# Cross-attention of a decoder layer on Trainium2: value products, output copies and output transposes one head step later

## The chip, the cores and the metric

The kernel runs on one core of one Trainium2 chip. The metric is the device time of one execution in microseconds (us). The core has five engines with a program each: TensorE (PE: matmuls and transposes; PEld in the profile is its weight loads), VectorE (DVE), ScalarE (ACT), GpSimd (POOL) and SyncE (SP, which issues DMAs). They run at the same time and wait for each other by semaphores only; each takes its own instructions in the order in which they were written.

## The reference, cut to what matters

The layer is self-attention, cross-attention and a mixture of eight experts, each behind a layer norm and with a residual, on `x` of 16 batches x 256 tokens x 128. The change touches the cross-attention alone:

```python
def _L0_xattn_ref(x, mem, Wq, Wkv, Wout, bout):     # x (16, 256, 128), mem (16, 64, 128)
    h, d = 16, 8                                    # heads, width of one
    q = x @ Wq
    k, v = jnp.split(jnp.concatenate((mem, x), axis=1) @ Wkv, 2, axis=-1)   # 320 keys
    q, k, v = (to_heads(t) for t in (q, k, v))
    dots = jnp.einsum('bhid,bhjd->bhij', q, k) * d ** -0.5
    dots = jnp.where(j_idx > i_idx + 64, -jnp.inf, dots)
    out = jnp.einsum('bhij,bhjd->bhid', jax.nn.softmax(dots, axis=-1), v)
    return out.transpose(0, 2, 1, 3).reshape(b, n, dim) @ Wout + bout
```

After it, `x + _L0_ffn_ref(_layernorm(x), ...)` picks two experts of eight for each token. The router of that step is computed inside the cross-attention stage, for two finished batches at a time.

## The kernel before

The kernel has three stages in time: self-attention (to about 540 us of the span), cross-attention (about 570 to 990 us), and the experts (from about 1020 us). Class `Cross` is the middle one. It handles the 16 batches one after the other, and in each batch the 16 heads in 16 *head steps* (h = 0 to 15). Four heads are a *unit* (u = 0 to 3); a batch has four. Two batches make one *round* (`par` 0 and 1). From the second round on (`routed`) the odd batch also carries the router's work for the two batches before. Of the 16 batches, six (b = 3, 5, ..., 13) are routed and prepare a next batch; nine (b = 0, 1, 2, 4, ..., 14) prepare a next batch and are not routed; b = 15 is routed and prepares none. The text calls them routed and plain batches.

What a head goes through:

- *Scores*, queries in the partitions, two heads at a time (`scores_products` and `scores_mask`, into banks 0 and 1). VectorE reduces them to the negated maximum of each query (`dve_max`, L764 and L765), in one pair of banks, so the next pair of scores waits for this pair's reductions. They run six heads ahead of the step: the even step h makes the scores of heads h+6 and h+7.
- *Shift*: once a unit's four maxima are there, VectorE writes them into two rows of the queries (`dve_shift`, L774 and L775), TensorE transposes these (`pe_shift`, L782), VectorE copies the result out (`dve_shifted`, L789).
- *Keys*: the scores again, but with keys in the partitions and the maximum subtracted (`keys_products` L754, `keys_mask` L804), one head ahead of the step, in two banks that take turns: keys(h+1) wait for the exponential of head h-1.
- *Exponential* of head h in step h on ScalarE (`act_exp`, L826).
- *Values*: for a whole unit 24 small products of the exponentials with the values (`pe_values`, L837), into bank O. ScalarE copies O out after every second unit (`act_output`, L845), TensorE transposes that (`pe_output`, L856), VectorE divides by the sums (`dve_output`, L867 and L869).

The order around the change is written out by hand, one function for each engine: `pe_round`, `dve_round` and `act_round` go through the steps and issue each piece of work at a fixed step. An even step of TensorE is `pe_both` (keys of one head and scores of two, interleaved), an odd one `pe_keys` alone: it makes no scores. In a step, `pe_front` comes after these and *ahead of* `pe_values`, `pe_output` and `pe_shift`:

```python
if h % 2 == 0 and scores[0] < self.k.B:
    self.pe_both(pe, keys, scores)
elif keys[0] < self.k.B:
    self.pe_keys(pe, *keys)
...
    self.pe_front(pe, b + 1, 1 - par, h)
...
if h % 4 == 0:
    self.pe_values(pe, *self.unit(b, par, h // 4 - 1))
```

The *front* work prepares the next batch while this one's heads run. Its steps: ScalarE splits the projected keys, values and queries (`act_front` with j = 1 and 2, L714 to L721); VectorE takes the low parts (`dve_front` in steps 3 and 4, L637 and L642); TensorE transposes the keys in step 5 (`pe_front` j = 5, L685, which waits for `lo_ready`, the end of L642); ScalarE copies them in steps 5 and 6 (L726, x_KT); TensorE transposes the queries in step 7 (L693), ScalarE copies them (L730, x_QT). The *early* work of the batch after that is in steps 7 to 13: layer norm, transposes (L653, L654), their copy (L701, x_XThi) and its low part (L626), and the projections (`pe_front` j = -3, L666) at the end of step 13, behind the shift. The *tail* of a batch (L877, L881, L886, L893) is in steps 7 to 10. The router adds transposes of TensorE in step 6 (L225), their copy on ScalarE in step 7 (L261, r_x), logits in step 8 (L231) and ranks in step 14.

Of the kernel before, what the change touches and what calls it, by code (L numbers as in the profile page):

```python
# [79 lines left out]
def bc(ap, axis, n):  # L80

    ap = ap.unsqueeze(axis)
    shape = list(ap.shape)
    shape[axis] = n
    return ap.broadcast_to(shape)
# [421 lines left out]
class Cross:  # L507
# [194 lines left out]

    def act_front(self, act, b, par, j, first=False):
        k = self.k
        if j in (1, 2):
            ready = self.kv01_ready if j == 1 else self.kvq_ready
            act.wait_ge(ready.sem, ready.value(b, 1))
            if j == 1 and not first:
                act.wait_ge(self.pv_done.sem, self.pv_done.value(b - 1, 0))
            for c in (0, 1) if j == 1 else (2,):  # L710
                n = P if c < 2 else self.KEYS - 2 * P
                kv = (self.Y[:, c * 256:(c + 1) * 256] if c < 2 else self.X[:, 0:256])[0:n]
                kh = lambda lo: kv[:, lo:lo + P].rearrange("p (h d) -> p h d", h=self.HEADS)
                act.activation(self.KS[0:n, c, :, 0:16].rearrange("p h (t d) -> p h t d", t=2), bc(kh(0), 2, 2),  # L714
                               ACT.Copy, scale=1 / WS)
                last = act.activation(self.V32[0:n, par, c, :, 0:8], kh(P), ACT.Copy, scale=1 / WS)
            if j == 2:
                for s in range(2):
                    q = self.X[:, 256 + s * P:256 + (s + 1) * P].rearrange("p (h d) -> p h d", h=self.HEADS)
                    act.activation(self.QS[:, par, s, :, 0:8], q, ACT.Copy, scale=self.D ** -0.5 / WS)  # L720
                    last = act.activation(self.QS[:, par, s, :, 16:24], q, ACT.Copy, scale=self.D ** -0.5 / WS)  # L721
            last.then_inc(self.hi_ready.sem, 1)
        if j in (5, 6):
            half = j - 5
            act.wait_ge(self.KT_ps.sem, self.KT_ps.value(b, half + 1))
            act.copy(self.KT[:, par, 2 * half:2 * half + 2, :].rearrange("p g q -> p (g q)"),  # L726
                     (self.Y, self.X)[half].bitcast(F16)[:, 0:6 * P]).then_inc(self.KT_ready.sem, 1)
        if j == 7:
            act.wait_ge(self.QT_ps.sem, self.QT_ps.value(b, 1))
            act.copy(self.QT[:, par, :, :].rearrange("p g q -> p (g q)"), self.X.bitcast(F16))\  # L730
                .then_inc(self.QT_ready.sem, 1)
# [210 lines left out]
    def pe_round(self, pe, i, routed):  # L942
        r = self.k.router
        for par in range(2):
            b = i * 2 + par
            for h in range(self.HEADS):
                more = b + 1 < self.k.B
                keys, scores = self.head(b, par, h + 1), self.head(b, par, h + self.AHEAD)
# [4 lines that stand above are left out]
                if routed and par == 1 and h == 11:  # L953
                    pe.wait_ge(r.shift_ready.sem, r.shift_ready.value(i - 1, 1))
                if more:
                    self.pe_front(pe, b + 1, 1 - par, h)
                elif h == 7:
                    pe.wait_ge(self.x_done.sem, self.x_done.value(b + 1, -1))
                if h in (7, 9):
                    self.tail(b, pe=pe, j=(h - 7) // 2)  # L960
                if h % 4 == 0:
                    self.pe_values(pe, *self.unit(b, par, h // 4 - 1))
                if h == 2:
                    self.pe_output(pe, b - 1, 1)
                if h == 10:
                    self.pe_output(pe, b, 0)
                if h % 4 == 1:
                    nb, npar, nh = self.head(b, par, h + 3)
                    if nb < self.k.B:
                        if h == 1 and par == 0 and i > 1:  # L970
                            pe.wait_ge(r.pos_ready.sem, r.pos_ready.value(i - 2, 1))
                        if h == 5:
                            pe.wait_ge(self.at_ready.sem, self.at_ready.value(b - 1, 2))
                        if h == 9 and routed and par == 1:
                            pe.wait_ge(r.x32_ready.sem, r.x32_ready.value(i - 1, 1))
                        if h == 13:
                            pe.wait_ge(self.at_ready.sem, self.at_ready.value(b, 1))
                        self.pe_shift(pe, nb, npar, nh // 4)
                if routed and par == 1:
                    if h == 6:  # L980
                        pe.wait_ge(self.QM_ready.sem, self.QM_ready.value(b, 3))
                        r.pe_transposes(pe, i - 1, self.Z)
                    if h == 8:
                        if more:
                            pe.wait_ge(self.QT_ready.sem, self.QT_ready.value(b + 1, 1))
                        r.pe_logits(pe, i - 1, self.X)
                    if h == 14:
                        if more:
                            pe.wait_ge(self.QM_ready.sem, self.QM_ready.value(b + 1, 1))
                        else:  # L990
                            pe.wait_ge(self.at_ready.sem, self.at_ready.value(b, 1))
                        r.pe_ranks(pe, i - 1, self.Z)
                if b + 2 < self.k.B:
                    self.pe_early(pe, b + 2, h)
                    if h == 13:
                        self.pe_front(pe, b + 2, par, -3)
# [31 lines left out]
    def dve_round(self, dve, sts, i, routed):  # L1028
        st, shift_st, tail_st = sts
        r = self.k.router  # L1030
        for par in range(2):
            b = i * 2 + par
            for h in range(self.HEADS):
                nb, _, nh = self.head(b, par, h + 2)
                if h % 4 == 2 and nb < self.k.B:
                    self.dve_shifted(dve, nb, nh // 4)
                nb, _, nh = self.head(b, par, h + self.AHEAD)
                if h % 2 == 0 and nb < self.k.B:
                    self.dve_max(dve, nb, nh // 2)
                nb, npar, nh = self.head(b, par, h + 4)  # L1040
                if h % 4 == 0 and nb < self.k.B:
                    self.dve_shift(dve, shift_st, nb, npar, nh // 4)
                if b + 1 < self.k.B:
                    self.dve_front(dve, b + 1, 1 - par, h)
                if h == 3:
                    self.dve_output(dve, tail_st, b - 1, 1)
                if h == 10:
                    self.tail(b, dve=dve, j=1)
                if h == 11:
                    self.dve_output(dve, tail_st, b, 0)  # L1050
                if b + 2 < self.k.B:
                    self.dve_early(dve, st, b + 2, h)
                if routed and par == 0:
                    if h == 1:
                        r.stats_of(dve, i - 1, 0)
                    if h == 13:
                        r.stats_of(dve, i - 1, 1)
                if routed and par == 1:
                    if h == 9:
                        r.shift(dve, i - 1, self.X)  # L1060
                    if h == 11:
                        r.pick_two(dve, i - 1)
                    if h == 15:
                        r.positions(dve, i - 1, self.Z)
# [16 lines left out]
    def act_round(self, act, i, routed):  # L1081
        r = self.k.router
        for par in range(2):
            b = i * 2 + par
            for h in range(self.HEADS):
                self.act_exp(act, b, h)
                if h == 1:
                    self.act_output(act, b - 1, 1)
                if h == 9:
                    self.act_output(act, b, 0)  # L1090
                if h == 8:
                    self.tail(b, act=act, j=0)
# [1515 lines left out]
```

## Time and profile before

| | |
|---|---|
| runs | median 1186.94 us of 3 (1185.81 to 1194.67) |
| the profiled execution | 1199.02 us, of which 1197.3 us are the profile's span |
| busy | PE 83%, PEld 61%, DVE 70%, ACT 48%, POOL 31% of the span |
| chain that ended last, by engine | DVE 43%, PE 38%, ACT 7%, issue 5%, POOL 2%, DMA 2% |
| chain, by line | L378 6%, L754 5%, L837 3%, L804 3%, L764 2%, L765 3%, L826 2% |

How to read it: the chain is followed back from the last instruction, at each step to what released it. It says which engine's work set the end, stage after stage. Lines 620 to 900 are those of `Cross`; none of the four busy engines is full in its stage, and the chain goes from one to the other. A busy TensorE is not TensorE at its peak, as the ends of its matmuls are modelled. DMA plays no part in this stage.

### The profile page before, as it was taken

The page shows a single profiled execution, that of the slowest core. Times are in us where ns is not written, and L with a number is a line of the kernel's source. Part 1 is how long each engine was busy: PE and PEld are TensorE (multiplying, and loading weights), DVE is VectorE, ACT ScalarE, POOL GpSimd, SP SyncE. Part 2 cuts the span into 40 slices and gives each one's busy share as a digit, 9 for nine tenths or more (in the row PEclk, how much of TensorE's full clock was granted, in tenths as well). Part 3 has the DMA queues.
Part 4 walks back from the last instruction along what each step waited for, and adds up shares of the span by engine and source line. Part 5 has one row for each costly group of instructions (what it writes and reads, how often), then busy time and mean ns, then how long its engine had stood idle before and what let it go on. Part 6 is the DMA issues. An engine that isn't in the chain of part 4 may idle for free.

```text
span 1197.3 us, 33753 instructions
## 1 busy us (share of the span) xinstructions
PE 996.3 (83%) x13530; PEld 734.6 (61%) x13530; DVE 832.7 (70%) x2786; ACT 580.4 (48%) x1301; POOL 372.6 (31%) x486
## 2 busy tenths in 40 slices
PE   3589999999999999985788888888888895399991
PEld 1357777777777777763455555655555553299991
DVE  5589999999999999853566677776777652244444
ACT  1245555555555555432455566655666541155550
POOL 6422222222222222302112244343533414355552
PEclk8599999999999999996799899999999865599996
DMA  5000000000000007995000000000000000122216
GB/s 125 1 2 11 2 11 2 11 2 11 2 11 2 11 2 171 207 204 91 6 2 2 4 18 17 4 20 2 20 11 11 20 2 19 49 78 75 80 57 210
DMA packets 61240, 47.46 MB, mean 40 GB/s; under 512 B 6317, under 2 KB 55376, under 8 KB 60576
## 3 DMA queue, kind: packets, MB, share of 16 engines
q1 hardware_dynamic: 56496, 36.71, 14.0%
q0 software_dynamic: 4592, 8.60, 2.2%
q8 instruction: 110, 1.80, 0.6%
q14 instruction: 42, 0.34, 0.1%
HBM read 17.57 MB, written 28.64 MB: 39 GB/s over the span
## 4 chain that ended last, share of the span: by engine, by line
DVE 43%; PE 38%; ACT 7%; issue 5%; POOL 2%; DMA 2%; SPq 2%; POOLq 0%; DVEq 0%; ACTq 0%
PE ps L378 6%; PE ps L754 5%; PE ps L837 3%; DVE a_mneg L1632 3%; DVE a_mixm L1758 3%; DVE x_mneg L765 3%; PE ps L804 3%; DVE a_mneg L1635 2%; PE ps L666 2%; PE ps L748 2%; DVE x_mneg L764 2%; ACT x_E L826 2%; DVE a_mixm L1761 2%; PE ps L366 2%; PE ps L367 1%
## 5 line engine op out<-in xcount | busy, mean ns | idle before, releaser
L826 ACT ACTIVATE x_E<-ps 128x512 f32<-128x512 f32 x256 | 153.1, 614 | 104.5 <-PE ps L804 104.5
L764 DVE TENSOR_REDUCE x_mneg<-ps 128x2 f32<-128x384 f32 x128 | 71.4, 558 | 93.1 <-PE ps L748 92.7
L754 PE MATMUL ps<-x_QM,x_KT 32*128 32x256 f16 (+2 forms) x768 | 104.5, 244 | 29.9 <-ACT x_E L826 20.2
L1592 POOL TENSOR_TENSOR a_rope<-a_qraw,rope_sb 128x144 f32<-128x144 f32 x32 | 16.0, 500 | 296.0 <-ACT a_sq L1548 296.0
L1685 ACT ACTIVATE a_E<-ps 128x512 f32<-128x512 f32 x128 | 77.9, 609 | 57.7 <-PE ps L1677 57.7
L765 DVE TENSOR_REDUCE x_mneg<-ps 128x2 f32<-128x640 f32 x128 | 104.3, 815 | 0.0
L478 POOL DMA_INDIRECT expert_rows<-f_ost,f_idu x78 | 76.7, 983 | 66.5 <-DVE f_ost L447 53.4
L754 PEld LDWEIGHTS ps<-x_QM,x_KT 32*128 32x128 f16 x768 | 54.2, 95 | 69.2 <-ACT x_E L826 25.9
L1715 ACT COPY a_OT<-ps 128x448 f32<-128x448 f32 x65 | 34.6, 532 | 123.3 <-PE ps L1696 123.3
L1677 PE MATMUL ps<-a_QT,a_KT 128*128 128x64 f16 (+2 forms) x1280 | 79.4, 210 | 0.0
L1112 POOL TENSOR_TENSOR x_rstd<-x_ve,minus_half 128x2 f32<-128x2 f32 x16 | 11.5, 718 | 215.4 <-DVE x_ve L622 215.4
L837 PE MATMUL ps<-x_E,x_V 128*10 128x256 f32 (+2 forms) x1560 | 76.0, 332 | 0.5 <-ACT x_E L826 0.5
L804 PE MATMUL ps<-maskk_x,identB 128*128 128x64 bf16 (+1 forms) x768 | 76.3, 211 | 0.0
L378 PE MATMUL ps<-W2f,f_h 128*128 x624 | 75.9, 275 | 0.0
L378 PEld LDWEIGHTS ps<-W2f,f_h 128*128 128x128 f32 x624 | 72.7, 192 | 0.5
L1696 PE MATMUL ps<-a_E,a_V 128*64 128x64 f32 (+2 forms) x1300 | 72.4, 258 | 0.1
L307 POOL DMA_INDIRECT sorted_rows<-r_rows,r_posu x64 | 62.6, 978 | 20.9 <-issue 20.9
L1677 PEld LDWEIGHTS ps<-a_QT,a_KT 128*128 128x128 f16 x1280 | 67.3, 98 | 0.0
L444 DVE TENSOR_TENSOR f_o<-ps,b_all 128x256 f32<-128x256 f32 x39 | 16.6, 425 | 72.7 <-issue 64.1
L409 ACT ACTIVATE f_h<-ps,b_sb 128x256 f32<-128x256 f32 x156 | 61.4, 474 | 5.8 <-PE ps L368 1.7
L837 PEld LDWEIGHTS ps<-x_E,x_V 128*10 128x10 f32 x1560 | 38.7, 96 | 32.7 <-issue 8.9
L1599 POOL TENSOR_TENSOR a_rq<-a_ms,minus_half 128x16 f32<-128x16 f32 (+1 forms) x32 | 56.9, 1797 | 2.6 <-DVE a_ms L1354 2.6
(361 smaller groups left out, 2731.6 us busy)
## 6 DMA issues: line engine op xcount, KB each, us to landing
sorted_rows<-pad_row SPq DMA_DIRECT2D x8, 2080.0 KB, 28.1
f_xs<-sorted_rows SPq DMA_DIRECT2D x39, 130.0 KB, 2.2
f_y<-expert_rows SPq DMA_DIRECT2D x4, 1024.0 KB, 8.1
ffn_raw<-in_L_ffn_W_dram SPq DMA_DIRECT2D x8, 256.0 KB, 2.6
out_dram<-f_y SPq DMA_DIRECT2D x8, 256.0 KB, 5.6
expert_rows<-f_ost,f_idu POOLq DMA_INDIRECT x78
sorted_rows<-r_rows,r_posu POOLq DMA_INDIRECT x64, 2.3
ctx_all<-in_ctx_dram SPq DMA_DIRECT2D x1, 512.0 KB, 7.2
```

Of the source, the lines that this page charges most:

```text
L307: pool.indirect_dma_start(self.k.xs_dram[:, :], bass.IndirectOffsetOnAxis(ap=self.posu[:, w, i:i + 1], axis=0), self.rows[:, i, w, :], Non ...
L378: last = pe.matmul(k.ps[:, 6 + g, s * P:(s + 1) * P], self.h32[:, g, c, s * P:(s + 1) * P], w2, start=(c == 0 and s == 0), stop=(c == self ...
L478: pool.indirect_dma_start(k.y_dram[:, :], bass.IndirectOffsetOnAxis(ap=self.idu[:, t % (2 * self.OBUF), s:s + 1], axis=0), self.ost[:, b, ...
L754: pe.matmul(out, weights, moving, start=start, stop=False, skip_group_check=True)
L764: dve.tensor_reduce(m[:, :, 0], S[:, :, 0:192], AX.X, ALU.max, negate=True)
L765: dve.tensor_reduce(m[:, :, 1], S[:, :, 192:512], AX.X, ALU.max, negate=True)\
L804: last = pe.matmul(self.t_bank(h)[:, at:at + n], self.k.identB[:, :], self.k.maskk_x[:, m:m + n], start=False, stop=True, skip_group_check ...
L826: act.activation(self.E32[:, u % 2, h % 4, :], self.t_bank(h), ACT.Exp).then_inc(self.exp_done.sem, 1)
L837: last = pe.matmul(self.O[32 * j:32 * j + self.VW, (u % 2) * 256 + q0:(u % 2 + 1) * 256], self.V32[:, par, c, 4 * u + j, :], self.E32[:, u ...
L1677: last = pe.matmul(T[:, at:at + n], self.KT[:, par, part, k0:k0 + P], self.QT[:, par, h, q0:q0 + n], start=False, stop=(part == 0), skip_g ...
L1685: act.activation(self.E32[:, h, :], self.t_bank(h), ACT.Exp).then_inc(self.exp_done.sem, 1)
L1696: last = pe.matmul(self.O[D * j:D * j + D, w * 256 + q0:w * 256 + q0 + n], self.V32[:, par, o, :], self.E32[:, 2 * p + j, at:at + n], star ...
```

## The change

Three pieces of work and one that stands in their way are issued later, with the same instructions:

- `pe_values` of a unit: in steps 1, 5, 9 and 13 instead of 0, 4, 8 and 12. In its new step it stands behind `pe_keys` and `pe_front`, and ahead of `pe_shift`.
- `act_output`: after the exponentials of heads 2 and 10 instead of 1 and 9.
- `pe_output`: in steps 3 and 11 instead of 2 and 10.
- `dve_output`: at the head of steps 4 and 12, ahead of `dve_max`, instead of in steps 3 and 11 behind it.
- `act_front` of the keys, values and queries: in steps 2 and 3 instead of 1 and 2 (its first part overwrites values that `pe_values` of step 1 reads).

```diff
     def act_front(self, act, b, par, j, first=False):
-        if j in (1, 2):
-            ready = self.kv01_ready if j == 1 else self.kvq_ready
+        if j in (2, 3):
+            ready = self.kv01_ready if j == 2 else self.kvq_ready
...
# pe_round
-                if h % 4 == 0:
+                if h % 4 == 1:
                     self.pe_values(pe, *self.unit(b, par, h // 4 - 1))
-                if h == 2:
+                if h == 3:
                     self.pe_output(pe, b - 1, 1)
-                if h == 10:
+                if h == 11:
                     self.pe_output(pe, b, 0)
...
# dve_round
+                if h == 4:
+                    self.dve_output(dve, tail_st, b - 1, 1)
+                if h == 12:
+                    self.dve_output(dve, tail_st, b, 0)
                 nb, _, nh = self.head(b, par, h + self.AHEAD)
                 if h % 2 == 0 and nb < self.k.B:
                     self.dve_max(dve, nb, nh // 2)
...
-                if h == 3:
-                    self.dve_output(dve, tail_st, b - 1, 1)
                 if h == 10:
                     self.tail(b, dve=dve, j=1)
-                if h == 11:
-                    self.dve_output(dve, tail_st, b, 0)
...
# act_round
-                if h == 1:
+                if h == 2:
                     self.act_output(act, b - 1, 1)
-                if h == 9:
+                if h == 10:
                     self.act_output(act, b, 0)
```

## Rows read from the trace of the kernel before

**Rows 1.** The page, part 1: busy us (share of the span) xinstructions.

```profile
PE 996.3 (83%) x13530; PEld 734.6 (61%) x13530; DVE 832.7 (70%) x2786; ACT 580.4 (48%) x1301; POOL 372.6 (31%) x486
```

**Rows 2.** Chain, 557 to 1000 us (start us, us, what): value products opening a batch.

```profile
656.67 1.03 PE ps L837 x24
...
710.23 1.03 PE ps L837 x24
...
761.62 1.03 PE ps L837 x24
...
788.74 1.03 PE ps L837 x24
...
813.09 1.03 PE ps L837 x24
```

**Rows 3.** Timeline of TensorE, plain batch, steps 2 to 6 (start us, us, ..., [idle before <-releaser]).

```profile
791.54 0.61 PE L856 MATMUL ps<-identF,x_OT 128*128 128x128 f32 x4
...
793.35 0.28 PE L754 MATMUL ps<-x_QM,x_KT 32*128 32x256 f16 x1 [0.67 <-ACT x_E L826]
...
794.12 1.06 PE L837 MATMUL ps<-x_E,x_V 128*10 128x256 f32 x24
...
795.11 0.39 PE L754 MATMUL ps<-x_QM,x_KT 32*128 32x256 f16 x3
...
796.73 0.84 PE L685 MATMUL ps<-ident,x_KS 128*128 128x128 f16 x12 [1.01 <-DVE x_QS L642]
...
797.62 0.28 PE L754 MATMUL ps<-x_QM,x_KT 32*128 32x256 f16 x1
```

**Rows 4.** Timeline of ScalarE and VectorE, same batch, steps 2 to 5.

```profile
791.12 0.65 ACT L826 ACTIVATE x_E<-ps 128x512 f32<-128x512 f32 x1
...
792.21 0.81 DVE L765 TENSOR_REDUCE x_mneg<-ps 128x2 f32<-128x640 f32 x1
...
792.65 1.14 ACT L826 ACTIVATE x_E<-ps 128x512 f32<-128x512 f32 x2
...
796.20 0.47 DVE L642 SCALAR_TENSOR_TENSOR x_QS<-ps,x_QS 128x128 f16<-128x128 f32 x2
```

**Rows 5.** Timeline of TensorE and ScalarE, same batch, steps 7 to 10.

```profile
799.32 0.62 PE L693 MATMUL ps<-ident,x_QS 128*128 128x128 f16 x8
...
799.98 1.01 ACT L730 COPY x_QT<-ps 128x1024 f16<-128x1024 f16 x1 [0.21 <-PE ps L693]
...
800.88 0.60 ACT L826 ACTIVATE x_E<-ps 128x512 f32<-128x512 f32 x1
...
801.85 0.39 PE L754 MATMUL ps<-x_QM,x_KT 32*128 32x256 f16 x3
...
803.03 0.28 PE L754 MATMUL ps<-x_QM,x_KT 32*128 32x256 f16 x1
```

**Rows 6.** Timeline, routed batch, steps 4 to 10.

```profile
766.75 0.28 PE L754 MATMUL ps<-x_QM,x_KT 32*128 32x256 f16 x1 [0.85 <-ACT x_E L826]
...
769.99 0.84 PE L685 MATMUL ps<-ident,x_KS 128*128 128x128 f16 x12 [0.87 <-DVE x_QS L642]
...
774.14 0.59 ACT L261 COPY r_x<-ps 128x512 f32<-128x512 f32 x1
...
777.28 0.28 PE L754 MATMUL ps<-x_QM,x_KT 32*128 32x256 f16 x1
```

**Rows 7.** Windows: engines' busy us (xinstructions), then granted clock, DMA share, GB/s.

```profile
660.00:690.00 30.00, 25.16 (x343) 17.02 (x343) 21.32 (x78) 16.71 (x43) 8.68 (x14) 0.89 0.03 8
...
720.00:750.00 30.00, 25.17 (x387) 17.60 (x387) 23.09 (x84) 18.68 (x41) 13.53 (x19) 1.00 0.06 20
...
930.00:960.00 30.00, 26.47 (x348) 17.36 (x347) 19.72 (x70) 16.28 (x37) 11.26 (x16) 0.83 0.06 19
```

**Rows 8.** Timeline of TensorE: step 13 of two routed batches, the shift's transposes.

```profile
678.80 0.27 PE L782 MATMUL ps<-ident,x_QS 128*128 128x128 f16 x2 [1.80 <-DVE x_QS L775]
...
783.76 0.27 PE L782 MATMUL ps<-ident,x_QS 128*128 128x128 f16 x2 [1.79 <-DVE x_QS L775]
```

More of the change, by code:

```diff
@@ L704, in act_front @@
         k = self.k
-        if j in (1, 2):
-            ready = self.kv01_ready if j == 1 else self.kvq_ready
+        if j in (2, 3):
+            ready = self.kv01_ready if j == 2 else self.kvq_ready
             act.wait_ge(ready.sem, ready.value(b, 1))
-            if j == 1 and not first:
+            if j == 2 and not first:
                 act.wait_ge(self.pv_done.sem, self.pv_done.value(b - 1, 0))
-            for c in (0, 1) if j == 1 else (2,):
+            for c in (0, 1) if j == 2 else (2,):
                 n = P if c < 2 else self.KEYS - 2 * P
@@ L716, in act_front @@
                 last = act.activation(self.V32[0:n, par, c, :, 0:8], kh(P), ACT.Copy, scale=1 / WS)
-            if j == 2:
+            if j == 3:
                 for s in range(2):
```

## The prediction

> **What bounds the kernel now.** I read the page first for the engines' shares: TensorE is busy for 83% of the span and VectorE for 70% [rows 1], so neither is full. Next the chain through the cross-attention, for the length of a batch. The first value products of successive batches start at 761.62, 788.74 and 813.09 us [rows 2]: a routed batch takes 27.12 us and a plain one 24.35 us. The reader is to see that the change is worth 15 times whatever it does to one batch, since 15 batches prepare a next one. Then the windows, for the clock: the 30 us windows from 600 to 930 us all have a granted clock of 1.00, that is 2.4 GHz, except the one from 660 to 690 us with 0.89; the next, 930 to 960 us, has 0.83 (three of these rows in [rows 7]). Last, and most of the work, the timeline of one plain and one routed batch, step by step, for what ends each wait of TensorE.
>
> In it TensorE waits at two places of the first steps. At step 4 the keys wait for an exponential: 0.67 us in the plain batch [rows 3] and 0.85 us in the routed one [rows 6]. At step 5 the key transposes L685 wait 1.01 us and 0.87 us for VectorE's L642 [rows 3, 6]. L642 stands at the end of a chain on VectorE: the reductions of step 4's scores, the shift, then the low parts. That chain starts with step 4's scores and not with anything that the change moves.
>
> **The change, part by part.** No instruction is added or removed, no DMA is touched and no queue of SP or POOL is passed; what changes is which wait each piece lies beside. I walk a batch by the distances of the rows.
>
> *Steps 0 to 2: nothing.* The value products take 0.99 us of TensorE (794.12 to 795.11) [rows 3]. In step 0 they lay between the scores and keys(2), and TensorE then waited for the shift anyway, whose time VectorE sets. In step 1 they lie in that wait. Step 2 starts where it did. The cover is VectorE's two reductions and the shift; without it the move would still cost nothing here, as the same products are issued by the same point.
>
> *Steps 2 to 4: a gain.* keys(2) are issued 0.99 us earlier, and ScalarE takes exp(2) ahead of the output copy and the first front part, not behind them. In the plain batch exp(2) started at 791.12 and exp(3) at 792.65 [rows 4]; exp(3) now follows its keys within about 0.7 us of step 2, near 791.6. Step 4 no longer waits for it (793.35 [rows 3]) but for the reductions of step 2, which end at 792.21 + 0.81 = 793.02 us [rows 4], so it starts near 793.15: 0.20 us gained. In the routed batch the same reading gives 765.96 in place of 766.75 [rows 6]: 0.79 us gained. The output transposes (0.54 us, 791.54 to the next keys) go behind keys(4) in the same gap. `dve_output` (about 0.55 us) at the head of step 4 lies in VectorE's wait for the new scores; at worst it delays the reductions by 0.1 us. `act_front` one step later ends near 793.1 us, and VectorE wants its last part only after the shift, near 796 us: 3 us of slack, so no cost. Were that slack gone, L642 would be late next, and with it L685.
>
> *Step 5: the loss.* From step 4's start to L685 are 796.73 - 793.35 = 3.38 us [rows 3], all set by VectorE: scores ready, two reductions, shift, low parts, with L642 issued at 796.20 [rows 4]. In these 3.38 us TensorE did step 4 (0.77 us), the value products (0.99 us), keys(6) (about 0.6 us), and idled 1.01 us. Now the value products stand *behind* `pe_front`, whose L685 waits for VectorE. They leave the gap, which becomes 2.0 us, and come after L685 in a stretch where TensorE had none: shift, then step 6. Queued behind the waiting L685 are now the value products, the shift's transposes and step 6's keys and scores, for which VectorE and ScalarE wait. So step 6 starts 0.99 us later less the gain: plain +0.79 us, routed +0.20 us.
>
> *Steps 6 to 10.* In the plain batch the query transposes L693 were held by ScalarE's key copies (799.32 [rows 5]), which are early by 0.2 us now; step 7 therefore takes up some of the loss and step 8 starts +0.6 us, bound by the reductions of step 6. In step 8 the value products used to hide a wait: keys(10) need exp(8), which stood on ScalarE behind the 1.01 us query copy. exp(8) ran 800.88 to 801.48, and keys(10) went at 801.85 [rows 5], held by the value products only. Now L693 is 0.3 us later, exp(8) ends near 801.8, keys(10) go near 801.9 after 0.4 us of idle, and the value products come on top: step 10 at 803.03 + 1.02 us. In the routed batch the router's logits stand in step 8 behind ScalarE's copy r_x (774.14 + 0.59 us [rows 6]), and the value products covered that wait as well. Now r_x ends near 774.9, the logits wait 0.7 us, and step 10 moves from 777.28 [rows 6] to 778.20: +0.92 us.
>
> *Steps 10 to 16: nothing given back.* Step 12 is bound by the reductions of step 10, and steps 13 and 14 by the shift, the projections and the reductions; all these start from step 10's scores. The value products of step 13 lie in the wait for the shift, as in step 1. The output work of steps 10 to 12 moves inside waits too.
>
> *Sum before the clock.* Nine plain batches by 1.02 us and six routed ones by 0.92 us: 9.2 + 5.5 = 14.7 us. The last batch has no `pe_front`, and I take it as nothing, with 1 us either way. Bounds: if step 8's wait for exp(8) and r_x doesn't come, the plain batch loses 0.6 and the routed one 0.2 us, +6.6 us in all; if nothing is gained at step 4 and everything else is lost, it is about 1.2 us for each, +18 us.
>
> *The clock.* The new gap matters for a second reason. In step 13 of the routed batches TensorE idled 1.80 us (678.80 [rows 8]), and the clock fell to 1.2 GHz in the stretch that followed; it did so in 2 of the 6 routed batches that have such a gap, the windows at 660 and 930 us [rows 7], while after the same 1.79 us at 783.76 [rows 8] it stayed at 2.4 GHz. Price: the pair of batches from 656.67 to 710.23 takes 53.56 us, and an undisturbed one (761.62 to 813.09) 51.47 us [rows 2]: 2.1 us for a fall. The new gap in step 5 is 2.0 us in nine plain batches and about 1.5 us in six routed ones; gaps of 1.0 us there brought no fall before. At 2 in 6 for the nine longer ones that is 3 falls or 6.3 us. I take 6 us. Both ends: none (0 us), all nine (19 us).
>
> The rows say that a gap of 1.8 us can be enough. The Trainium skill, "TensorE: Matmul & The Clock Gate", section "Why this matters for your kernels", asks for no idle gaps above about 3 us between bursts of matmuls; by it alone the new gap would be harmless and the sum 14.7 us. By the trace it is near 21 us. The measured gaps decide, so I keep the larger.
>
> Total: 14.7 + 6 = about +21 us. Against the profiled execution's own 1199.02 us this gives 1220; its time lies 12 us above the median of the runs, a difference that no part of the sum depends on, so I carry the +21 to the median: 1186.94 + 21 = 1208 us.
>
> **The rivals.**
>
> 1. *Absorbed.* The later steps give back what step 5 takes, because the chain after step 6 is VectorE's and ScalarE's: their reductions and exponentials follow their own rhythm. For it: VectorE is at 70%, and steps 10 to 14 are bound by it. Against: its reductions start only when TensorE has made the scores, so a late step 6 shifts the rhythm. With the lower bound and no fall: +6.6 us, 1193.5 us.
> 2. *Faster.* The gain of step 4 lasts and the value products find cover in steps 5 to 8. One mechanism: scores of step 4 go 0.2 or 0.8 us earlier, the whole VectorE chain with them, and TensorE catches up 1 us by step 8. It decides the sign if TensorE has at least 1 us of idle between step 6 and step 8 in the kernel before. In the plain batch I find about 0.6 us (the 2.48 us from step 6 to step 8 hold 1.9 us of its work), so it speaks against. Time: 9 x 0.2 + 6 x 0.79 = 6.5 us less, 1180.4 us.
> 3. *The clock decides.* The gap of 2.0 us lets the clock fall in every plain batch: 9 x 2.1 = 19 us on top of 14.7, 1221 us. For it: the gap is longer than those that were followed by a fall. Against: 4 of 6 gaps of 1.8 us had none.
> 4. *No effect.* The moved work lies in the same waits, within 2 us: 1187 us. Against it is the written order: L685 before the values.
>
> **How the numbers follow.** Forecast (0 to 5 falls, 1199 to 1214 us) 0.60; rival 3 (above 1214) 0.12; rival 1 (1190 to 1199) 0.15; rival 4 0.05; rival 2 0.08. A measurement of this kernel can tell about 1% from no change, 12 us, so 1198.8 us and above is slower: 0.60 and 0.12 give 0.72; rivals 1, 4 and part of 2 give 0.21 for the same; 0.07 for faster. The range leaves out rivals 2 and 4 and the top of 3: 1191 to 1222 us. The forecast's own range is 1199 to 1214 us.
>
> **What would show it.** In the profile of the changed kernel: L685 of a plain batch with an idle of 2.0 us before it, released by L642, and the value products right behind it; the step 4 keys with 0.2 us or less of waiting for an exponential; an idle before keys(10) in step 8 released by ACT x_E, and before L231 in routed batches released by ACT r_x; batches of 25.4 and 28.0 us; a clock below 1.00 in two to four more windows. I would be wrong if step 6 kept its distance to step 4 (4.27 us, plain), if steps 8 to 10 kept their 2.93 us, or if the clock fell everywhere or nowhere.

## The result, and the profile after

| | before | changed |
|---|---|---|
| runs | median 1188.56 us of 4 (1185.81 to 1194.67) | median 1237.48 us of 4 (1236.4 to 1243.14) |
| ratio | | 1.0417, 95% interval 1.0371 to 1.0463 |
| the profiled execution | 1199.02 us, span 1197.3 | 1243.14 us, span 1241.4 |
| clock granted on average, 600 to 985 us | 0.95 | 0.86 |

The change costs 49 us. The forecast was 21 us slower, with a range up to 1222 us: the sign is right, the size is not. A run more than 1.5% above the fastest of its kernel is left out of the medians below; this is one run, of e4, of 1229.87 us, with which its median would be 1221.89 us (+35.0).

The page of the changed kernel, part 1 (answers to [rows 1]):

```profile
PE 1034.8 (83%) x13530; PEld 752.2 (61%) x13530; DVE 831.3 (67%) x2786; ACT 584.2 (47%) x1301; POOL 372.6 (30%) x486
```

The same instructions, and 38.5 us more of busy time on TensorE alone: its matmuls themselves take longer. That is the first sign of the clock. The timeline of TensorE in a plain batch of the changed kernel that keeps its clock, steps 2 to 10 (answers to [rows 3, 5]):

```profile
700.06 0.64 PE L856 MATMUL ps<-identF,x_OT 128*128 128x128 f32 x4
701.16 0.26 PE L754 MATMUL ps<-x_QM,x_KT 32*128 32x256 f16 x1 [0.46 <-DVE x_mneg L765]
...
701.93 0.39 PE L754 MATMUL ps<-x_QM,x_KT 32*128 32x256 f16 x3
...
704.55 0.84 PE L685 MATMUL ps<-ident,x_KS 128*128 128x128 f16 x12 [2.01 <-DVE x_QS L642]
...
705.33 1.06 PE L837 MATMUL ps<-x_E,x_V 128*10 128x256 f32 x24
...
706.53 0.28 PE L754 MATMUL ps<-x_QM,x_KT 32*128 32x256 f16 x1
...
709.97 0.39 PE L754 MATMUL ps<-x_QM,x_KT 32*128 32x256 f16 x3 [0.28 <-ACT x_E L826]
...
712.24 0.28 PE L754 MATMUL ps<-x_QM,x_KT 32*128 32x256 f16 x1
```

Four things are to be seen. Step 4 waits for the reductions (x_mneg) and no longer for an exponential. L685 waits 2.01 us for L642 instead of 1.01 us. The value products stand behind it, so from step 4 to step 6 are 706.53 - 701.16 = 5.37 us, where they were 4.27 us [rows 3]. And keys(10) wait for exp(8). From the view by line, L685 over 600 to 985 us, the idle time ahead of its matmuls and loads, first before, then changed; and for the changed kernel the logits L231, which waited for nothing before:

```profile
  DVE x_QS L642: 24.7, 26
```

```profile
  DVE x_QS L642: 48.9, 26
```

```profile
  ACT x_QT L730: 5.0, 6
  ACT r_x L261: 4.1, 6
```

Then the windows of the changed kernel (answers to [rows 7]; the clock is the number after POOL's count):

```profile
690.00:720.00 30.00, 23.90 (x369) 16.24 (x358) 20.94 (x68) 15.28 (x34) 13.81 (x20) 1.00 0.06 20
750.00:780.00 30.00, 26.59 (x313) 16.61 (x313) 18.21 (x55) 15.15 (x33) 11.02 (x13) 0.70 0.06 20
930.00:960.00 30.00, 26.82 (x310) 16.69 (x312) 17.35 (x50) 15.15 (x33) 11.03 (x13) 0.69 0.06 20
```

A window of 30 us can now have a clock of 0.70, which before none from 600 to 930 us had. Of the eleven such windows from 600 to 930 us ten are below 1.00, where one was before; the prediction had said two to four more, and that it would be wrong if the clock fell everywhere. What that does to a batch is in the chain of the changed kernel, by the starts of the projections L666, of which there is one set for each batch:

```profile
692.03 1.61 PE ps L666 x15
717.60 1.61 PE ps L666 x15
...
747.32 2.88 PE ps L666 x15
...
779.85 1.61 PE ps L666 x15
```

The plain batch at full clock takes 25.57 us, about 1.2 us more than before [rows 2], and the one with a clock of 0.70 takes 32.53 us. The loss has two parts, the waits that the prediction walked through and the clock, whose share is far larger than forecast.

### The profile page after: what moved, and what is told of

It is laid out like the page before. It is cut to its first block, busy times and chain, and to the rows that moved or that the text cites. A ratio compares the mean times of both kernels' runs of the same rounds, so it can differ in the third digit from the quotient of the medians.

```text
span 1241.4 us, 33752 instructions
## 1 busy us (share of the span) xinstructions
PE 1034.8 (83%) x13530; PEld 752.2 (61%) x13530; DVE 831.3 (67%) x2786; ACT 584.2 (47%) x1301; POOL 372.6 (30%) x486
## 4 chain that ended last, share of the span: by engine, by line
DVE 44%; PE 42%; issue 5%; ACT 3%; POOL 2%; SPq 2%; DMA 1%; POOLq 0%; DVEq 0%; ACTq 0%
PE ps L754 6%; PE ps L378 6%; PE ps L837 5%; DVE x_mneg L765 4%; PE ps L804 4%; DVE a_mneg L1632 3%; DVE a_mixm L1758 3%; DVE x_mneg L764 3%; PE ps L666 3%; PE ps L748 3%; DVE a_mneg L1635 2%; DVE a_mixm L1761 1%; PE ps L782 1%; PE ps L366 1%; PE ps L367 1%
## 5 line engine op out<-in xcount | busy, mean ns | idle before, releaser
L754 PE MATMUL ps<-x_QM,x_KT 32*128 32x256 f16 (+2 forms) x768 | 109.1, 253 | 26.1 <-DVE x_mneg L765 16.7
L837 PE MATMUL ps<-x_E,x_V 128*10 128x256 f32 (+2 forms) x1560 | 89.3, 375 | 0.5 <-ACT x_E L826 0.5
L804 PE MATMUL ps<-maskk_x,identB 128*128 128x64 bf16 (+1 forms) x768 | 78.5, 215 | 0.0
L789 DVE COPY x_QM<-ps 128x256 f16<-128x256 f16 x64 | 18.6, 290 | 80.0 <-PE ps L782 79.5
L837 PEld LDWEIGHTS ps<-x_E,x_V 128*10 128x10 f32 x1560 | 42.2, 104 | 41.3 <-issue 21.3
```

What stands on the lines that cost most here:

```text
L754: pe.matmul(out, weights, moving, start=start, stop=False, skip_group_check=True)
L804: last = pe.matmul(self.t_bank(h)[:, at:at + n], self.k.identB[:, :], self.k.maskk_x[:, m:m + n], start=False, stop=True, skip_group_check ...
L837: last = pe.matmul(self.O[32 * j:32 * j + self.VW, (u % 2) * 256 + q0:(u % 2 + 1) * 256], self.V32[:, par, c, 4 * u + j, :], self.E32[:, u ...
```

## The experiments

Twelve kernels ran, in three groups; each group has its own runs of the kernel before on the same chip, and the differences below are to those (medians 1186.91, 1189.74 and 1187.56 us). *Theory A*: the value products of unit 0 stand behind the key transposes' wait, and the gap ahead of it lets the clock fall. *Rival B*: ScalarE's copies and front work a step later cause it. *Rival C*: the clock is not what is paid for.

| run | what it is | us | to before | clock, 600 to 985 us |
|---|---|---|---|---|
| e1 | changed, value products ahead of pe_front | 1202.69 | +15.8 | 0.95 |
| e2 | before, unit 0 in step 5 | 1234.30 | +47.4 | 0.86 |
| e3 | changed, step 5 filled | 1223.28 | +36.4 | 0.92 |
| e4 | before, second half's step 9 move | 1219.40 | +32.5 | |
| e5 | changed, all waits filled | 1205.91 | +16.2 | 0.98 |
| e6 | before, filled | 1182.56 | -7.2 | 1.00 |
| e7 | e1, filled | 1193.20 | +3.5 | 0.99 |
| e8 | changed, value products as before | 1181.61 | -8.1 | 0.98 |
| e9 | e8, filled | 1175.59 | -12.0 | 0.99 |
| e10 | e8, value products in steps 1, 4, 8, 13 | 1181.46 | -6.1 | 0.97 |
| e11 | e2, filled | 1197.07 | +9.5 | 1.00 |
| e12 | e4, filled | 1202.82 | +15.3 | 0.96 |

**e1, the order put back.** Against the changed kernel:

```diff
+                if h % 4 == 1:
+                    self.pe_values(pe, *self.unit(b, par, h // 4 - 1))
                 if more:
                     self.pe_front(pe, b + 1, 1 - par, h)
...
-                if h % 4 == 1:
-                    self.pe_values(pe, *self.unit(b, par, h // 4 - 1))
```

> The changed kernel with one order put back: in steps 1, 5, 9 and 13 the value products are issued ahead of pe_front (and so ahead of the key transposes L685), everything else as changed. Theory A (the value products of unit 0 stand behind L685's wait: 1 us of TensorE uncovered in each of 15 batches, and the 2.0 us gap ahead of it lets the clock fall): nearly all of the 49 us comes back, 1180 to 1195 us, gap before L685 near 1.0 us. Rival B (the loss comes from ScalarE's output copy and front a step later): the time stays at 1225 us or more.

Measured 1202.69 us, ratio 1.0119 (1.0091 to 1.0148). One exchange of two calls gives back 35 of the 51 us, so A holds for most and B as the main cause is out. But 16 us stay, more than A allows. In its trace the clock fell behind the wait of step 13 (1.6 us) in all six routed batches, where before it had in two of six, at 1.8 us [rows 8].

**e2, that move alone.** Against the kernel before:

```diff
-                if h % 4 == 0:
+                if h in (0, 5, 8, 12):
                     self.pe_values(pe, *self.unit(b, par, h // 4 - 1))
```

> The kernel before with one move: the value products of unit 0 go from step 4 to step 5, behind pe_front. No copy, output or front work is moved. Theory A: 15 x 1.0 us of waiting and the clock falls with it, 1215 to 1238 us, gap before L685 near 2.0 us. Rival B: within 5 us of the kernel before, 1184 to 1194 us.

Measured 1234.30 us, ratio 1.0386 (1.0356 to 1.0416): one of the four moved units makes nearly the whole loss, as A says.

**e3, the gap of step 5 filled.** Against the changed kernel:

```diff
+                if h == 5 and more:
+                    pe.wait_ge(self.OT_ready.sem, self.OT_ready.value(b, 0))
+                    for n in range(12):
+                        pe.matmul(self.O[:, 0:256], self.k.ident16[:, :], self.k.Wkv_hi[:, :], start=(n == 0),
+                                  stop=(n == 11), skip_group_check=True)
                 if more:
                     self.pe_front(pe, b + 1, 1 - par, h)
```

> The changed kernel with 12 matmuls of 256 columns that nobody reads, issued in step 5 ahead of pe_front (about 1.3 us at 2.4 GHz) so that TensorE is not idle in the gap. They add work and take no wait away. Theory A with the clock as its larger part: the clock stays at 1.00 in most of the stage and the time is that of the waits alone, 1188 + 15 x 1.2 = 1206 us (1200 to 1215). Rival C (the clock falls for another reason, or costs little): 1235 us or more.

Measured 1223.28 us: neither. Work that is of no use made the kernel 14 us faster, so the clock is paid for and C is out. But 17 us more than the waits' 1206 remained: with step 5 filled, the clock fell elsewhere (0.92 over the stage).

**e4, the second half's move alone.** Against the kernel before (dve_output of step 12 as in the change):

```diff
-                if h % 4 == 0:
+                if h in (0, 4, 9, 12):
                     self.pe_values(pe, *self.unit(b, par, h // 4 - 1))
...
-                if h == 10:
+                if h == 11:
                     self.pe_output(pe, b, 0)
...
-                if h == 9:
+                if h == 10:
                     self.act_output(act, b, 0)
```

> The kernel before with the second half's move alone: value products of unit 1 in step 9, act_output after exp(10), pe_output in step 11, dve_output at the head of step 12; steps 0 to 7 and act_front as before. Theory A with the term of steps 8 to 10 as predicted: 0.1 to 0.5 us in each of 15 batches, 1190 to 1197 us, clock as before. Rival B: 1210 us or more.

Measured 1219.40 us (1208.55 to 1224.37 over three runs), ratio 1.0248 (1.0181 to 1.0315); I had expected 1190 to 1197. This was the largest surprise: a move without any gap of 2 us costs some 33 us as well, though by how much is uncertain, as the runs lie far apart. The two moves alone cost 47 and 33 us, and the changed kernel, which has both, 51: the losses do not add up. The theory changed: it is not the size of a gap, but *moving value products away from where they stood*, also beside short waits, that lets the clock fall. The next four runs fill the longer waits to take the clock out.

**e5 and e6, both kernels filled.** `pe_fill(pe, b, half, n)` waits for the output copy and issues n matmuls of 256 columns into the free half of bank O; nobody reads them. Numbers for e5, with those of e6 in brackets:

```diff
+                if h == 5 and more:
+                    self.pe_fill(pe, b, 0, 12)           # (6)
                 if more:
                     self.pe_front(pe, b + 1, 1 - par, h)
...
+                        if h == 13 and routed and par == 1:
+                            self.pe_fill(pe, b, 1, 12)   # (12)
                         self.pe_shift(pe, nb, npar, nh // 4)
...
+                if h == 3:
+                    self.pe_fill(pe, b, 0, 3)            # (4)
+                if h == 7:
+                    self.pe_fill(pe, b, 0, 2)            # (none)
+                if h == 15 and more:
+                    self.pe_fill(pe, b, 1, 6)            # (6)
```

> The changed kernel with matmuls of 256 columns that nobody reads in each of TensorE's waits: 3 in step 3, 12 in step 5 ahead of pe_front, 2 in step 7, 12 in step 13 of routed batches ahead of the shift, 6 in step 15. After the first four runs the falls of the clock, not the waits, look like the larger part of the loss (22 stretches at 1.2 GHz in the changed kernel, 4 before, and they moved when only step 5 was filled). If so, the granted clock is 1.00 through the stage and the time is that of the waits: 1187 + 15 x 1.2 = 1205 us, less 2 to 6 us for falls that the kernel before has: 1199 to 1208 us. If the waits are the larger part: 1220 us or more at a clock of 1.00.

> The kernel before with such matmuls in its waits: 4 in step 3, 6 in step 5, 12 in step 13 of routed batches, 6 in step 15. It has the same clock as the filled changed kernel, so the difference of the two is what the waits cost without the clock: 15 to 20 us. Its own time: 1180 to 1187 us if the two falls in routed step 13 are gone (2.1 us each) and nothing is delayed; above 1190 us if the extra matmuls delay the work behind them.

Measured 1205.91 and 1182.56 us (ratio 1.0117, 1.0087 to 1.0148, and 0.9932, 0.9914 to 0.9951). Both windows as expected. The changed kernel gets 31.6 us faster by matmuls that do nothing, and the kernel before 7 us. The chain of e6 and then of e5, by the L666 of each batch:

```profile
729.48 1.61 PE ps L666 x15
753.76 1.61 PE ps L666 x15
780.87 1.61 PE ps L666 x15
```

```profile
739.17 1.61 PE ps L666 x15
764.83 1.61 PE ps L666 x15
793.06 1.61 PE ps L666 x15
```

Plain 24.28 and routed 27.11 us in e6, where the kernel before has 24.27 and 27.12 us from set to set, so the filling delays nothing. Plain 25.66 and routed 28.23 us in e5: +1.38 and +1.12 us of waits at the same clock. (The first two plain batches read +1.14 and +1.11 us: there step 4 still starts 0.25 us earlier than in e6, and in the one shown it does not.) Over 15 batches that is about 18 us. The clock still fell in four of the six routed batches of e5, which take 29.5 to 29.7 us.

**e7, the order put back, filled** (e1 with 3, 5, 2, 12 and 6 matmuls in steps 3, 5, 7, 13 and 15).

> The kernel of the first run (changed, but value products ahead of pe_front) with 3, 5, 2, 12 and 6 such matmuls in steps 3, 5, 7, 13 (routed) and 15. At a full clock the walk gives 0.2 us (plain) and 0.8 us (routed) gained at step 4, 0.3 to 0.5 us lost in steps 8 to 10, and nothing at step 5: within 5 us of the filled kernel before. If the step 5 order were not the cause of the waits: 15 us above it.

Measured 1193.20 us (1189.77 to 1198.78, 10 runs), 10.6 us above e6 and so twice what I had expected. The step 5 order is worth 12.7 us with the waits filled (1205.91 - 1193.20); what remains is in part the wait of steps 8 to 10 (from step 6 to step 10 a plain batch takes 6.21 us, where e6 takes 5.42; I had put 0.3 to 0.5 us), in part two falls, in routed batches of 28.69 and 28.70 us where the others take 27.19.

**e8, value products as before.** Against the changed kernel:

```diff
-                if h % 4 == 1:
+                if h % 4 == 0:
                     self.pe_values(pe, *self.unit(b, par, h // 4 - 1))
```

> The changed kernel with the value products in steps 0, 4, 8 and 12 again; the output copies, transposes and divisions and act_front stay a step later. If the value products carry the whole loss (their wait at step 5 and the clock), it is within 6 us of the kernel before or faster: 1180 to 1193 us. If ScalarE's work a step later has a part of its own: 1200 us or more.

Measured 1181.61 us, ratio 0.9927 (0.991 to 0.9945). ScalarE's, VectorE's and the transposes' moves have no cost at all; they are the good part of the change. Rival B is out. The timeline of e8, routed batch, steps 1 to 4:

```profile
757.05 0.60 ACT L826 ACTIVATE x_E<-ps 128x512 f32<-128x512 f32 x1
...
757.55 0.58 ACT L845 COPY x_OT<-ps 128x512 f32<-128x512 f32 x1
...
759.85 0.26 PE L754 MATMUL ps<-x_QM,x_KT 32*128 32x256 f16 x1 [0.46 <-DVE x_mneg L765]
```

exp(2) runs ahead of the output copy, and step 4 waits 0.46 us for the reductions instead of 0.85 us for an exponential [rows 6]. Its chain:

```profile
750.79 1.61 PE ps L666 x15
777.14 1.61 PE ps L666 x15
801.17 1.61 PE ps L666 x15
```

Routed 26.35 and plain 24.03 us: 0.77 and 0.32 us less than before [rows 2]. The prediction had 0.79 and 0.20 us at step 4. The routed batches all gain alike. The plain ones do not: in e9, where no fall disturbs them, three take 23.95 to 24.02 us and four 24.19 to 24.28, as in e6 to 0.02 us.

**e9 to e12.** e9 is e8 with 1, 6, 12 and 6 matmuls in steps 3, 5, 13 and 15; e10 is e8 with `if h in (1, 4, 8, 13)` for the value products; e11 and e12 are e2 and e4 with the filling of e6, except for 12 matmuls in e11's step 5.

> The kernel with the value products in steps 0, 4, 8 and 12 and all the rest changed, with matmuls that nobody reads: 1 in step 3, 6 in step 5, 12 in step 13 of routed batches, 6 in step 15. The unfilled one had two falls of the clock in routed step 13, 1.4 us each in its step times. If they are gone: 2 to 4 us less than it, 1177 to 1180 us. If the filling delays anything, no gain: 1181 us or more.

1175.59 us (1174.5 to 1176.79), ratio 0.9886 (0.9849 to 0.9923), better than expected, and the fastest kernel of this study: 62 us less than the changed one.

> As the run with the value products in steps 0, 4, 8 and 12, but in steps 1, 4, 8 and 13. The prediction costs the moves to steps 1 and 13 at nothing, as they lie in the wait for the shift: the step times at a full clock are the same, 1179 to 1184 us if the clock holds. If they cost a wait of their own: 0.3 us or more in each of 15 batches. If they let the clock fall: a longer time with the same step times at 1.00.

1181.46 us, within 2 us of e8 by either measure. The moves to steps 1 and 13 cost no wait, as predicted. Its step 13 also answers e1: the wait ahead of the shift is the same to 0.01 us, e1 first, each with the window behind it.

```profile
736.10 0.27 PE L782 MATMUL ps<-ident,x_QS 128*128 128x128 f16 x2 [1.60 <-DVE x_QS L775]
```

```profile
736.30:739.50 3.20, 3.18 (x23) 2.07 (x22) 0.33 (x2) 0.00 (x0) 0.00 (x0) 0.50 0.00 0
```

```profile
729.46 0.27 PE L782 MATMUL ps<-ident,x_QS 128*128 128x128 f16 x2 [1.59 <-DVE x_QS L775]
```

```profile
729.50:733.50 4.00, 3.36 (x46) 2.41 (x46) 1.81 (x5) 1.18 (x2) 0.00 (x0) 1.00 0.01 4
```

Behind it the clock was 0.50 in all six routed batches of e1 and 1.00 in all six of e10, whose falls come elsewhere.

> The filled kernel before with the value products of unit 0 in step 5 behind pe_front, 12 such matmuls ahead of it. Without the clock the move costs its wait alone, about 1.0 us in each of 15 batches: 1182.6 + 15 = 1197 us (1194 to 1202). If the clock was not the rest of the 47 us of this move, it stays above 1215 us.

1197.07 us, where I had said 1197, and a clock of 1.00. Its chain has plain and routed batches of 25.20 and 28.16 us:

```profile
736.14 1.61 PE ps L666 x15
761.34 1.61 PE ps L666 x15
789.50 1.61 PE ps L666 x15
```

That is +0.92 and +1.05 us to e6: the value products' 0.99 us, bare, 15 us over 15 batches. Unfilled, the same move costs 47 us; the other 32 us are the clock.

> The filled kernel before with the second half's move alone (unit 1 in step 9, its output copy, transposes and division a step later). Without the clock: 0.4 us (plain) and 0.6 us (routed) in steps 8 to 10, 1182.6 + 8 = 1190 us (1186 to 1196), with a fall left where the logits wait. If the clock was not the rest of this move's 35 us, it stays above 1210 us.

1202.82 us, above the 1186 to 1196 expected. The clock still fell in step 8 of all six routed batches, where nothing was filled. One of them, timeline and windows of e12:

```profile
780.64 0.62 PE L693 MATMUL ps<-ident,x_QS 128*128 128x128 f16 x8
781.10 0.39 PE L877 MATMUL ps<-identF,x_at 128*128 128x128 f32 x2
...
782.94 1.03 PE L231 MATMUL ps<-Wg_sb,r_x 128*128 128x8 f32 x8 [0.69 <-ACT r_x L261]
...
784.97 1.83 PE L837 MATMUL ps<-x_E,x_V 128*10 128x256 f32 x23
```

```profile
778.50:781.90 3.40, 3.40 (x55) 2.58 (x52) 2.31 (x9) 3.09 (x5) 0.00 (x0) 1.00 0.02 5
781.90:785.10 3.20, 2.51 (x29) 2.10 (x30) 2.35 (x8) 2.71 (x6) 2.79 (x4) 1.00 0.00 0
785.10:788.50 3.40, 3.40 (x41) 1.82 (x34) 0.32 (x2) 1.22 (x4) 0.23 (x1) 0.50 0.00 0
```

The only wait there was 0.69 us long. Before the change the 24 value products of unit 1 stood in its place, and the clock held there in every routed batch. Behind the fall the value products take 1.83 us instead of 1.06.

## Why the prediction was wrong

By its own steps:

- *Steps 0 to 2 and step 13: nothing.* Right (e10).
- *Steps 2 to 4: a gain of 0.20 and 0.79 us.* Right for the routed batches, 0.77 us (e8), and released by the reductions as it said. Of the plain ones the prediction had walked the one with the largest gain, 0.32 us; four of seven gain nothing (e9).
- *Step 5: +0.99 us, gap 2.0 us.* The mechanism is right. The idle by L642 was 2.01 us in one plain batch and 1.83 to 1.86 us in the others. From step 4 to step 6 it is 1.10 us more (5.37 for 4.27 us), of which a plain batch gets back 0.17 us by step 8.
- *Steps 6 to 10.* The mechanism is right: keys(10) wait for exp(8), 0.28 us, and the logits for r_x, which they never did before. From step 8 to step 10 a plain batch loses 0.47 us (3.40 for 2.93 us), forecast 0.4 us. The batches at full clock are 28.23 us where 28.0 were forecast for the routed ones, and 25.57 and 25.66 where 25.4 were for the plain ones.
- *Sum before the clock, 14.7 us.* About 18 us measured, at the upper bound of 18.
- *The clock, 6 us: this step failed.* It is 49 - 18 = 31 us of the loss. The filled pair agrees: e5 is 31.6 us below the changed kernel and e6 7.2 us below the one before, which leaves 23 us between them, the 18 us of waits and the falls that e5 still has. What was wrong is how often the clock falls. I counted candidate gaps by their length, so only step 5 of nine plain batches was taken, for three falls of the length seen before. In fact it fell at step 5 of plain and routed batches and elsewhere too, and not behind the longest gap of all, the 2.01 us (the window from 690 to 720 us has 1.00); e12 shows falls beside waits of 0.7 us, once value products are moved away. The price was about right. These are the windows of the kernel before, from the first to the last set of L666 of the chain and over the priced pair of batches, and then of the changed kernel, from the first set to the last and over the batch of 32.53 us:

```profile
603.57:938.29 334.72, 279.84 (x4226) 192.00 (x4226) 242.23 (x808) 199.60 (x447) 116.12 (x163) 0.99 0.03 10
656.67:710.23 53.56, 45.27 (x657) 30.62 (x661) 37.62 (x128) 30.80 (x70) 20.25 (x29) 0.94 0.04 12
```

```profile
609.10:991.75 382.65, 324.75 (x4226) 212.48 (x4227) 240.81 (x808) 202.90 (x447) 116.41 (x163) 0.85 0.03 9
747.32:779.85 32.53, 29.12 (x326) 18.29 (x326) 18.35 (x55) 15.15 (x33) 11.02 (x13) 0.69 0.06 18
```

  The clock has two levels here, 0.50 and 1.00, so a mean of 0.94 over 53.56 us is 2 x 0.06 x 53.56 = 6.4 us at 1.2 GHz. In the same way the changed kernel spends about 115 us there and the kernel before 7 us; the three falls of the forecast would have been 19 us. Each us at 1.2 GHz costs 2.1 / 6.4 = 0.33 us in the priced pair, 31 / 108 = 0.29 us in the whole stage, and about 0.35 us in the batch of 32.53 us (7.0 us for 20). These are estimates, as the mean has two digits. At 1.2 GHz L685 and the value products behind it take 1.46 + 1.90 us instead of 0.84 + 1.06, all of it uncovered, as this batch and its windows from 760.9 us show at 0.50:

```profile
760.03 0.29 PE L804 MATMUL ps<-maskk_x,identB 128*128 128x64 bf16 x3
762.18 1.46 PE L685 MATMUL ps<-ident,x_KS 128*128 128x128 f16 x12 [1.86 <-DVE x_QS L642]
763.57 1.90 PE L837 MATMUL ps<-x_E,x_V 128*10 128x256 f32 x24
```

```profile
757.50:760.90 3.40, 2.37 (x30) 1.54 (x29) 3.22 (x8) 2.50 (x9) 2.48 (x4) 1.00 0.12 39
760.90:764.30 3.40, 2.12 (x20) 1.49 (x24) 1.15 (x6) 1.26 (x3) 2.62 (x3) 0.50 0.20 65
764.30:767.70 3.40, 3.40 (x42) 1.87 (x35) 0.87 (x3) 1.32 (x3) 0.00 (x0) 0.50 0.07 21
767.70:771.10 3.40, 3.40 (x32) 2.35 (x31) 2.13 (x9) 2.26 (x4) 1.55 (x3) 0.50 0.00 0
```

  Here the clock was at 1.2 GHz from 760.9 us on. The last keys (L804) had ended at 760.32 us, and the gap of 1.86 us ahead of L685 was 0.6 us old.

Rival 3, the clock decides, was the nearest case: 1221 us, for 1237.48. It too took one fall for each gap of 2 us, and not the time at 1.2 GHz that followed.

The Trainium skill, "TensorE: Matmul & The Clock Gate", section "Why this matters for your kernels", asks for no idle gaps above about 3 us; by it alone the sum would have stayed 14.7 us. The traces here do not agree. No idle gap of TensorE from 600 to 985 us was longer than the 2.01 us shown, in either kernel. A wait of 0.69 us was followed by a fall in six of six cases (e12), one of 1.6 us in six of six (e1) and in none of six (e10), and one of 1.8 us in two of six [rows 8]. So the length of the idle gap does not decide it. What does isn't settled here: moving value products away from steps 4 and 8 let the clock fall, moving those of steps 0 and 12 did not (e10 has a clock of 0.97, e8 0.98), and no run says why.

Rivals 1 and 4 are out. Rival 2's gain at step 4 exists, but the kernel is faster for it only without the moves to steps 5 and 9 (e8).

## What to carry to other kernels

Work that waits for nothing belongs *ahead* of an instruction that waits, on an engine that takes its queue in order: one exchange of two calls was worth 35 us, 13 of them with the waits filled. When dense matmuls are moved out of a stretch that is already thin, ask for the clock of that stretch, not only for the wait, and price all the time that it may spend at 1.2 GHz (here about 0.3 us for each us), and not only the gaps that look long. And a bundle of moves is to be taken apart: here the part on ScalarE, VectorE and the transposes made the kernel 0.7% faster, and the part with the value products hid it.

## What was not expected of the hardware

Matmuls whose result nobody reads made kernels faster: 31.6 us on the changed one (1237.48 to 1205.91), 7 us on the one before, 37 us on e2 (1234.30 to 1197.07, e11). They held the granted clock at 0.98 to 1.00 over 600 to 985 us where it was 0.86 and 0.95, and cost next to nothing: the undisturbed batches of e6 are as long as those of the kernel before, but for one of 24.51 us where 24.34 were.
